# Keys and q of the first two groups copied inside SBUF, and the prologue's order around the first maxima

### What is the reference?

```python
def _L0_xattn_ref(x, y, Wq, bq, Wk, bk, Wv, bv, W1, b1, W2, b2):
    q = (x @ Wq + bq).reshape(B, N, NUM_HEADS, HEAD_DIM)
    k = (y @ Wk + bk).reshape(B, M, NUM_HEADS, HEAD_DIM)
    v = (y @ Wv + bv).reshape(B, M, NUM_HEADS, HEAD_DIM)
    scores = jnp.einsum('bnhd,bmhd->bhnm', q, k) * scale
    attn = jax.nn.softmax(scores, axis=-1)
    out = jnp.einsum('bhnm,bmhd->bnhd', attn, v).reshape(B, N, IMAGE_DIM)
    h = jax.nn.relu(out @ W1 + b1)
    return h @ W2 + b2
...
x = x + jnp.tanh(g_xattn[0]) * _L0_xattn_ref(_layernorm(x, axis=-1), ctx_768, ...)
x = x + jnp.tanh(g_ffn[0]) * _L0_ffn_ref(_layernorm(x, axis=-1), ...)   # 16 experts, top 64 tokens of each
return x
```

### Which lines change?

For groups 0 and 1 the split parts of the keys stay in two long SBUF tiles (`key_parts`) and are copied from there to the rows of the group, in two spans of columns; q of block 0 is copied the same way. The order of the weights' columns is changed so that a group's heads lie on 32 neighbouring partitions. The other keys and q still go through DRAM. Twelve of the 13 value products stand ahead of the first chunk and projection 4 behind it; 14 filler products ahead of the first chunk are gone, and two stand behind each of chunks 1, 3 and 5; the other work comes after every second chunk. The moments of blocks 1 and 2 move in between the chunks, and there are four split buffers where there were six.

```diff
-PM = HM // 2
...
-FIRST_Q, NORMAL_AFTER = 5, 7
-LATE_MOMENTS = {8 + 2 * t: (NB - 1, t) for t in range(QT)}
-GPSIMD_ORDER = [("inverse", 0), ("split", 4), ("inverse", 1), ("inverse", 2), ("split", 6), ("inverse", 3)] + [
-    ("split", c) for c in range(7, NPROJ)]
+FIRST_Q, NORMAL_AFTER, EARLY_VALUES = 5, 7, 12
+LATE_MOMENTS = {at + 2 * t: (b, t) for b, at in ((1, 8), (2, 18), (3, 28)) for t in range(QT)}
+GPSIMD_ORDER = [("inverse", 0), ("split", 4), ("inverse", 1), ("split", 6), ("split", 7), ("split", 8), ("inverse", 2),
+                ("split", 9), ("inverse", 3)] + [("split", c) for c in range(10, NPROJ)]
 ON_VECTOR = [c for c in range(NPROJ) if c not in ON_GPSIMD]
-SPLIT_BUFS = 6
+SPLIT_BUFS = 4
+KEY_SPANS = [(0, CHUNKS[2][0]), (CHUNKS[2][0], SP - CHUNKS[2][0])]
+SPAN_OF = {c: PROJ[c][2] // CHUNKS[2][0] for c in range(NPROJ) if PROJ[c][:2] == ("k", 0)}
 SPREAD = 0.85
-SPLITS_IN = {"probs0": [12], "probs1": [13], "probs2": [14, 15], "pv_raw": [10, 11]}
+AWAKE_AT = (1, 3, 5)
+SPLITS_IN = {"probs2": [12, 13], "pv_raw": [14, 15]}
...
-                 for buf in (p_flat[:, 0:4 * QB], p_flat[:, 4 * QB:8 * QB], split_own[:, 0, :], split_own[:, 1, :])]
+                 for buf in (split_own[:, 0, :], split_own[:, 1, :])]
...
+        key_parts = [p_flat[:, j * SP:(j + 1) * SP] for j in range(2)]
...
+            def direct(g, into, high, low, order, done):
+
                 for side in range(2):
...
+                    rows = slice(side * HALF + g % 2 * PG * DH, side * HALF + (g % 2 + 1) * PG * DH)
+                    for j, which in enumerate(order):
+                        at = side * HALF + j * DH
+                        sp.dma_start(into[at:at + DH, :, :], (low if which else high)[rows, :]).then_inc(done, 16)
+
+            def copy_keys(g, span):
+
+                c0, n = KEY_SPANS[span]
+                for c in SPAN_OF:
+                    if SPAN_OF[c] == span:
+                        wait_split(c)
+                high, low = (key_parts[j][:, c0:c0 + n] for j in range(2))
+                direct(g, k_rows[g][:, :, c0:c0 + n], high, low, (0, 0, 1), k_copied[g][span])
...
+            def first_q(g):
+
+                wait_split(FIRST_Q)
+                direct(g, q_rows[g], part(FIRST_Q, 0, QB), part(FIRST_Q, 1, QB), (0, 1, 0), q_loaded[g])
...
-            store(0)
-            store(1)
-            relay_first_keys(0)
+            copy_keys(0, 0)
+            copy_keys(0, 1)
+            first_q(0)
             load_x(1)
-            store(2)
-            relay_first_keys(1)
             load_x(2)
-            store(3)
-            relay_first_keys(2)
-            store(FIRST_Q)
-            relay_first_keys(3)
-            sp.wait_ge(stored[FIRST_Q], 32)
-            load_q(Step(0))
+            copy_keys(1, 0)
+            copy_keys(1, 1)
+            first_q(1)
             load_x(3)
             load_ones()
             store(4)
-            relay_k(1)
-            load_q(Step(1))
...
                 if c >= SPLIT_BUFS:
-                    act.wait_ge(stored[c - SPLIT_BUFS], 32)
+                    buffer_free(c - SPLIT_BUFS)
...
-            for b in range(1, NB - 1):
-                x_moments(b)
...
+                elif what == "awake":
+                    stay_awake(i, ps_v)
                 else:
-                    if i == 0:
-                        pe.wait_ge(proj_free, 6 + KT)
-                        stay_awake(14)
                     row_max(i)
...
-    order = sum((halves("proj", c) for c in range(4)), []) + halves("xt", 0) + halves("proj", FIRST_Q) + halves("proj", 4)
-    order += sum((halves("v", v) for v in range(KT)), [])
-    rest = sum((halves("proj", c) for c in range(6, 10)), [])
+    order = sum((halves("proj", c) for c in range(4)), []) + halves("xt", 0) + halves("proj", FIRST_Q)
+    order += sum((halves("v", v) for v in range(EARLY_VALUES)), [])
+    rest = sum((halves("v", v) for v in range(EARLY_VALUES, KT)), [])
+    rest += halves("proj", 4) + sum((halves("proj", c) for c in range(6, 10)), [])
...
-    cost = {"proj": 2.0, "xt": 1.5}
+    cost = {"proj": 2.0, "xt": 1.5, "v": 0.9}
...
         order.append(chunk)
-        while rest and spent < (i + 1) / (SPREAD * len(chunks)) * total:
+        if i in AWAKE_AT:
+            order.append(("awake", 2, 0))
+        while rest and i % 2 and spent < (i + 1) / (SPREAD * len(chunks)) * total:
...
-        return a.reshape(-1, 2, PM, 2, DH).transpose(0, 1, 3, 2, 4).reshape(-1, D)
+        return a.reshape(-1, 2, 2, PG, 2, DH).transpose(0, 1, 4, 2, 5, 3).reshape(-1, D)
```

More of the change, by code:

```diff
@@ L344, in flamingo @@
                   (x2_flat[:, 0:QB], x2_flat[:, QB:2 * QB], cand_space[:, 0:QB])]
-        q_scr = [dram(f"q_scr{m}", [HM, 2, DH, T], F32) for m in range(2)]
-        k_scr = [dram(f"k_scr{m}", [HM, 2, DH, SP], F32) for m in range(2)]
+        key_parts = [p_flat[:, j * SP:(j + 1) * SP] for j in range(2)]
+        q_scr = [dram(f"q_scr{m}", [4, 2, PG * DH, T], F32) for m in range(2)]
+        k_scr = dram("k_scr", [4, 2, PG * DH, SP], F32)
         xn2_scr = dram("xn2_scr", [T - QB, D], F32)
@@ L378, in flamingo @@
         stored = [sem(f"stored{c}") for c in range(NPROJ)]
-        k_relaid = [sem(f"k_relaid{g}") for g in range(NG)]
+        k_copied = [[sem(f"k_copied{g}_{span}") for span in range(2)] for g in range(2)]
+        k_relaid = [sem(f"k_relaid{g}") for g in (2, 3)]
         q_loaded = [sem(f"q_loaded{g}") for g in range(NG)]
@@ L462, in part @@
         def part(c, j, n):
+            if c in SPAN_OF:
+                return key_parts[j][:, PROJ[c][2]:PROJ[c][2] + n]
             return SPLIT[c % SPLIT_BUFS][1 + j][:, 0:n]
@@ L468, in scores_of @@
             return x.bitcast(F32R)
-        NEG_DMAS, ATT_DMAS, ROW_DMAS = 4 * 16, HG * 16, 4 * 16
+        NEG_DMAS, ATT_DMAS, ROW_DMAS, DIRECT_DMAS = 4 * 16, HG * 16, 4 * 16, 6 * 16
         def bank(s, name):
@@ L529, in store @@
                 kind, m, c0, n = PROJ[c]
-                scr = (k_scr if kind == "k" else q_scr)[m]
                 sp.wait_ge(part1_ready, FILL_OF[c] + 1)
                 for j in range(2):
-                    if j and c in ON_VECTOR:
-                        sp.wait_ge(split_v, ON_VECTOR.index(c) + 1)
-                    elif j:
+                    if j:
                         sp.wait_ge(split_g, ON_GPSIMD.index(c) + 1)
+                    scr = q_scr[m] if kind == "q" else k_scr
                     sp.dma_start(scr[:, j, :, c0:c0 + n], part(c, j, n)).then_inc(stored[c], 16)
-            def relay_keys(g, c0, n):
-                m, p0 = g // 2, g % 2 * PG
-                for side in range(2):
[L543 to L548, removed]
@@ L550, in relay_k, with wait_split @@
-            def relay_k(g):
+            def wait_split(c):
+                if c in ON_VECTOR:
+                    sp.wait_ge(split_v, ON_VECTOR.index(c) + 1)
+                else:
+                    sp.wait_ge(split_g, ON_GPSIMD.index(c) + 1)
+            def direct(g, into, high, low, order, done):
+                for side in range(2):
+                    rows = slice(side * HALF + g % 2 * PG * DH, side * HALF + (g % 2 + 1) * PG * DH)
+                    for j, which in enumerate(order):
+                        at = side * HALF + j * DH
+                        sp.dma_start(into[at:at + DH, :, :], (low if which else high)[rows, :]).then_inc(done, 16)
@@ L552, in relay_k, with relay_keys @@
+            def copy_keys(g, span):
[5 more added lines that the diff above has]
+                direct(g, k_rows[g][:, :, c0:c0 + n], high, low, (0, 0, 1), k_copied[g][span])
+            def relay_keys(g):
                 for c in range(NPROJ):
-                    if PROJ[c][:2] == ("k", g // 2):
+                    if PROJ[c][:2] == ("k", 1):
@@ L554, in relay_k @@
                         sp.wait_ge(stored[c], 32)
[L555 to L560, removed]
+                for side in range(2):
+                    src, row = k_scr[side * 2 + g % 2], side * HALF
+                    sp.dma_start(k_rows[g][row:row + DH, :, :],
+                                 src[0].rearrange("(d a) n -> d a n", a=PG)).then_inc(k_relaid[g - 2], 16)
+                    sp.dma_start(k_rows[g][row + DH:row + 3 * DH, :, :],
+                                 src.rearrange("j (d a) n -> (j d) a n", a=PG)).then_inc(k_relaid[g - 2], 16)
@@ L562, in load_q @@
+            def first_q(g):
+                wait_split(FIRST_Q)
+                direct(g, q_rows[g], part(FIRST_Q, 0, QB), part(FIRST_Q, 1, QB), (0, 1, 0), q_loaded[g])
             def load_q(s):
-                m, p0 = s.g // 2, s.g % 2 * PG
+                m = s.g // 2
                 for side in range(2):
-                    src = q_scr[m][side * PM + p0:side * PM + p0 + PG, :, :, bass.ds(s.block(scale=QB), QB)]
+                    src = q_scr[m][side * 2 + s.g % 2, :, :, bass.ds(s.block(scale=QB), QB)]
@@ L567, in load_q @@
                     row = side * HALF
```

(40 more changed lines are left out.)

### What does the profiler show before the change?

One profiled execution on the slowest core, in us unless ns is written; L12 is line 12 of the kernel. 1 busy time (PEld: TensorE's weight loads), 2 busy tenths in 40 slices (PEclk: granted clock), 3 DMA queues, 4 the chain that ended last, 5 costly groups with the idle time before them and its releaser, 6 DMA issues.

```text
span 777.6 us, 12284 instructions
## 1 busy us (share of the span) xinstructions
PE 707.3 (91%) x4492; PEld 316.8 (41%) x4492; DVE 600.2 (77%) x1191; ACT 518.7 (67%) x1033; POOL 107.9 (14%) x114
## 2 busy tenths in 40 slices
PE   8899999999999999999999999999999999856950
PEld 5654433333333434443344354434445322344520
DVE  2278899999999888999898899988878975355420
ACT  2636387878888887778878877787776888530200
POOL 1223100000501000003010000301000301253560
PEclk8999899999999999999999999999999999988995
DMA  5775491030401101010121010103000631594235
GB/s 152 211 144 181 112 120 31 1 91 2 137 7 52 29 1 29 2 30 1 40 75 29 2 29 2 29 2 112 5 25 2 218 111 32 171 291 129 38 33 111
DMA packets 42808, 54.86 MB, mean 71 GB/s; under 512 B 7098, under 2 KB 33739, under 8 KB 42364
## 3 DMA queue, kind: packets, MB, share of 16 engines
q1 hardware_dynamic: 39084, 47.97, 22.8%
q0 software_dynamic: 2576, 5.25, 3.7%
q10 hardware_dynamic: 1088, 0.85, 0.5%
HBM read 35.36 MB, written 18.24 MB: 69 GB/s over the span
## 4 chain that ended last, share of the span: by engine, by line
PE 80%; DVE 6%; ACT 6%; DMA 3%; issue 2%; POOL 0%; SPq 0%; POOLq 0%; ACTq 0%
PE ps_v L1473 25%; PE ps_s L1488 16%; PE ps_a L1379 16%; PE ps_s L1330 4%; DVE cmax L1075 3%; PE ps_a L1417 3%; PE ps_a L1412 3%; ACT region L969 2%; PE ps_s L1624 2%; PE ps_a L1384 2%; PE ps_s L1353 1%; PE ps_s L1318 1%; ACT split_own L969 1%; DMA ctx_sb<-in_ctx_t 1%; PE ps_a L1445 1%
## 5 line engine op out<-in xcount | busy, mean ns | idle before, releaser
L1075 DVE TENSOR_REDUCE cmax<-ps_a 128x1 f32<-128x512 f32 x768 | 483.2, 683 | 61.9 <-PE ps_a L1379 57.2
L969 ACT ACTIVATE region<-ps_s 128x512 f32<-128x512 f32 (+1 forms) x543 | 289.6, 602 | 78.7 <-PE ps_s L1488 77.3
L1488 PE MATMUL ps_s<-rows 50*128 50x512 f32 (+1 forms) x807 | 289.8, 446 | 9.4 <-ACT region L969 6.2
L1379 PE MATMUL ps_a<-rows 48*128 48x512 f32 x768 | 272.9, 446 | 3.4 <-DVE cmax L1075 1.9
L1488 PEld LDWEIGHTS ps_s<-rows 50*128 50x128 f32 (+1 forms) x807 | 128.9, 183 | 121.4 <-ACT region L969 78.0
L1379 PEld LDWEIGHTS ps_a<-rows 48*128 48x128 f32 x768 | 124.3, 186 | 130.3 <-DVE cmax L1075 106.7
L969 ACT ACTIVATE split_own<-ps_s 128x512 f32<-128x512 f32 (+1 forms) x264 | 142.2, 601 | 36.3 <-PE ps_s L1488 33.4
L1473 PE MATMUL ps_v<-region 128*17 128x512 f32 (+1 forms) x1112 | 148.7, 607 | 2.1 <-ACT region L969 1.4
L1473 PE MATMUL ps_v<-split_own,region 128*17 128x512 f32 (+1 forms) x552 | 72.6, 598 | 0.8 <-ACT split_own L969 0.8
L776 POOL TENSOR_SCALAR std<-moments 128x4 f32<-128x4 f32 x3 | 0.7, 231 | 275.5 <-DVE moments L1019 275.5
L1318 PE MATMUL ps_s<-zeros 128*128 128x256 f32 x96 | 26.8, 444 | 12.4 <-DVE finalists L1221 10.6
(11 more groups left out here) (165 smaller groups left out, 505.3 us busy)
## 6 DMA issues: line engine op xcount, KB each, us to landing
region<-in_ew SPq DMA_DIRECT2D x10, 1024.0 KB, 11.1
rows<-q_scr SPq DMA_DIRECT2D x32, 128.0 KB, 2.8
rows<-k_scr SPq DMA_DIRECT2D x6, 400.5 KB, 12.5
rows<-q_scr SPq DMA_DIRECT2D x32, 64.0 KB, 2.8
odd_sum<-zeros SPq DMA_DIRECT2D x1, 2048.0 KB, 7.9
out<-x SPq DMA_DIRECT2D x4, 512.0 KB, 6.1
out<-odd_sum POOLq DMA_DIRECT2D x1, 2048.0 KB, 12.9
att_raw<-pv_raw SPq DMA_DIRECT2D x60, 32.0 KB, 2.0
```

The lines of the kernel that those rows point to most:

```text
L969: act.activation(probs(s, kt)[0:keys, h, :], score_bank(s, j)[0:keys, :], ACT.Exp, scale=SCALE).then_inc(exp_done, 1)
L1075: dve.reduce_max(into[:, h % 2, h // 2, t, c:c + 1], bank, AX.X).then_inc(a_free, 1)
L1379: last = pe.matmul(bank, scores_of(q_rows[s.g][rows, h // 2, t * 128:(t + 1) * 128]), scores_of(k_rows[s.g][rows, h // 2, c * 512:(c + 1) ...
L1488: pe.matmul(score_bank(s, j)[0:keys, :], scores_of(k_rows[s.g][rows, h // 2, kt * 128:kt * 128 + keys]), scores_of(q_rows[s.g][rows, h // ...
```

### How fast was the old version?

| | before |
|---|---|
| median of 3 runs | 779.03 us |
| profiled execution, its own time | 779.39 us |
| its span | 777.6 us |
| granted TensorE clock, mean | 0.963 |
| busy: TensorE / VectorE / ScalarE / GpSimd | 707.3 / 600.2 / 518.7 / 107.9 us |
| chain that ended last: TensorE / VectorE / ScalarE / DMA | 80 / 6 / 6 / 3% |

### What did the forecast say?

Bound first by the way of the first keys and q, then by TensorE and VectorE together; 9 us from the earlier start less 4 us of added work is 5 us off, giving 774.0 us, range 768.5 to 780.5.

### Faster or slower?

The kernel now needs 1.1% more time.

The kernel became slower: 789.98 us (median of 4 runs, 788.49 to 791.56) against 780.03 us for the kernel before in the same comparison. The ratio is 1.0113, with a 95% interval of 1.0074 to 1.0151, which makes about 8.8 us lost; the two medians differ by 9.95 us.

The account below looks back on a forecast made before the run.

Parts of the forecast that it names:

- The start: Ahead of the maxima: one key projection, one value product and the fillers gone, so the first maximum comes about 9 us earlier.
- 0.43 us for an issue: On SyncE after the q split ends at 25.76: six copy issues of 0.43 us each, ending near 28.5.
- The added work: In the stage of maxima: a projection, a value product, fillers and two blocks of moments add 4 us to 47.
- its own sum of 5.0: TensorE's added work in the stage: projection 1.4, value product 0.9, twelve filler instructions 2.7, together 5.0 us.
- the discount from 5 to 4: In the stage, TensorE takes in 5.0 us, but 4 us are added, with the note that TensorE and VectorE alternate.
- the row of 7.96 us in ten: Profile figure cited for the stage of maxima before the change: VectorE busy 7.96 of ten us, TensorE 9.83.
- the length of the stage: First maximum to first score: 47 us before plus 4 us of added work gives 51, so steps start near 85.
- the place of the waits: Behind the start of the steps: nothing changes but where the waits for stores fall; no time was given for it.
- The counter-case: Four buffers, with GpSimd's splits queued behind late moments, block projections, TensorE and VectorE: stage 60 us instead of 51, 783 us.
- From the first score to the time: Behind the first score nothing else changes, so the net 5 us earlier counts in full as 5 us off the time.

### Why was the prediction wrong?

The prediction was 774 us, in a range of 768.5 to 780.5: 5 us off by an earlier start, less what the stage of the maxima (from the first row maximum to the first score) gives back. The kernel took 789.98 us, by the ratio 1.13% more than before, which is about 8.8 us.

**The main cause** is the shape in which the change writes keys and q to DRAM. To place a group's heads on neighbouring partitions it declares the DRAM tensors as four blocks of 32 rows, where there were eight blocks of 16. While nothing but stores ran (60 to 80 us), the DMA share was 0.27 at 96 GB/s after the change and 0.53 at 187 GB/s before it: about four engines of 16 in place of eight. With the DRAM tensors written from 128 rows alone the kernel took 783.43 us (1.0039 of the kernel before), which takes back some two thirds of the loss. The second cause is that SyncE issues the first of these stores, that of projection 4, only at 48.78 us, behind eight copies of constant ones. Issuing it ahead of them gained nothing by itself, 789.58 us (1.0140), but together with the wide stores the kernel took 777.84 us (0.9961, 0.9930 to 0.9993).

The Trainium skill, "DMA: Bandwidth & Descriptors", section "Why a DMA increments its semaphore by 16 and not by 1", has the rule: the number of engines is the largest one up to 16 that divides the size of the slowest dimension on both sides, so four blocks against 128 partitions give 4 engines and eight blocks give 8. The traces agree, with shares of 0.27 and 0.53.

**The start, forecast about 9 us earlier, was right.** The first maximum began at 33.39 instead of 43.15 us, 9.8 us earlier, right behind the value products, as the prediction had it. Its 0.43 us for an issue did not hold, as the six copies of q took SyncE 3.77 us, but this cost nothing: TensorE's products ended later.

**The added work, forecast at 4 us, was undersized by about 2.** It took the stage from 47 to 51 us for one projection, one value product, six filler products and two blocks of moments. With wide stores and the earlier issue the stage lasted 53.2 us (32.69 to 85.89), 6.3 more than the 46.9 before. TensorE's busy time in it grew by 4.9 us (45.0 to 49.9), as its own sum of 5.0 had said, and its idle time by 1.4 us (1.9 to 3.3). So no row bore out the discount from 5 to 4. VectorE had less room than the row of 7.96 us in ten suggested: over the whole stage before it was busy for 41.8 of 46.9 us.

**The step that failed** is the length of the stage, 51 us, which was added up from work on TensorE and VectorE alone. The stores entered it at nothing, without a reason; all that was said of them is that the place of the waits for them would change. Their duration changed. At 96 GB/s the two parts of a key projection, 400 KB, take 4.3 us, and one was made every 3.0 us (evacuated at 42.77 and 45.79); those of a q projection, 512 KB, take 5.5 us, and two were made in 9.2 us where nothing held them up (54.98 to 64.14 us). Eleven projections go that way, with four buffers. So the stage lasted 63.9 us. Of the 12.9 us above the forecast, 2.2 are those of the added work. Against the 53.2 us of the kernel with wide stores and the earlier issue (the mended kernel below), the other 10.7 us are:

- 5.25 us in which TensorE idled. ScalarE waited 6.14 us for the store of projection 4 to free a buffer, and the transposed x that TensorE needed came behind it in ScalarE's order.
- 3.8 us net at half clock. From 61.00 to 71.19 us four projection halves and their maxima took 10.2 us; the same work took 5.9 (54.98 to 60.91) in the mended kernel, where TensorE had not idled. Of these 4.3 us, 0.5 came back right behind, where in the mended kernel TensorE waited for VectorE.
- 1.6 us at the end. From the last run of maxima to the first score it took 6.5 us against 4.9, as the rows of negated maxima came late.

These are not three independent savings. Where fillers kept the clock at full speed and the stores were left alone, the last run of maxima began 4.0 us earlier, yet the first score came at 97.06 instead of 97.25 us: it then waited 4.78 us for the copies of the negated maxima behind the stores, and the kernel took 788.63 us (1.0117). While stores run on four engines, their backlog holds the end of the stage; the clock decides only where the time is waited.

**The counter-case was near.** The prediction's own way to a slower kernel was that four buffers instead of six would block the projections, for a stage of 60 us and 783 us. The buffers did block them, but it put this down to GpSimd's splits behind late moments. ScalarE's wait ended with a DMA. The trace before already had a sign of it: a DMA share of 0.53 that did not move for nearly 20 us (60 to 80) means a queue of stores without a pause, on half of the engines. There was little slack there to halve.

**From the first score to the time.** The forecast took this one to one. In the mended kernel the first score came 4.2 us earlier than in the kernel before and about 3 us were gained (0.39%); the profile shows where some is lost. In both kernels TensorE follows VectorE's pace in the last run of maxima, and the first step then begins below full clock: the ten microseconds from the first score on were granted 0.72 in the kernel before, and 0.50 in the mended kernel. The last result left PSUM 2.1 us earlier. In the change itself the first score was 7.2 us late and the time about 8.8 us by the ratio. The profiled execution lost 3.9 us behind the last step, of which about 3 lie in expert products at half clock. The mended kernel shows a shorter such stretch, the kernel before and the one with the earlier issue alone show none. With one profile of each kernel it stays open whether this stretch varies from run to run or belongs to the change, and with it the remaining 1.6 us (2.8 by the medians).

**Not tried:** stores on eight engines within the new layout, and six buffers with stores on four. The mended kernel writes on 16, so the runs show that four engines are too few here with four buffers, not that eight would be enough. Its reads back from DRAM also differ (six copies for a group instead of four), but they are issued only from 84.99 us on, so they bear on nothing ahead of the first score.

### What carries over to other kernels?

When a change gives a tensor in DRAM a new shape, look at the outermost dimension of every transfer that writes or reads it: the bytes may be the same and the number of DMA engines half. A DMA share that stands still at a fraction, as at 0.27 and 0.53 here, points to a queue bound to a few engines, and it should be priced together with the number of buffers that wait for it. Removing one visible symptom behind such a queue gained nothing here, neither with the slow clock avoided nor with the late store issued early; the rate had to be mended first.

### What did the runs show of the hardware?

- Stores of 200 to 256 KB from SBUF to DRAM ran at about 96 GB/s (DMA share 0.27) with four blocks outermost and 187 GB/s (0.53) with eight; from 128 rows half-microsecond slices reached 350 to 385 GB/s and a store of 256 KB landed in 2.4 us.
- With wide stores alone TensorE fell to half clock within an idle stretch of only 1.90 us, and its matmuls ran at that clock from 57.4 to about 67 us. Where it did fillers for 5.01 us and then idled for 1.37, it kept full clock.
- With four-engine stores outstanding, issuing four more took SyncE 10.03 us, 2.4 to 2.5 us each, where the same four from 128 rows took it 0.32 us each. So the copies that it issued behind them were late too.
- The copies from SBUF to SBUF, 32 partitions to 16, kept the DMA engines at a share of 1.04 for 137 GB/s (25 to 30 us), where the kernel before, with stores, reads back and loads in that stretch, moved 241 GB/s at 0.84. Twelve of them took SyncE 7.75 us to issue.
